# Eight extra 128x128 products in TensorE's routing part of an attention and mixture-of-experts kernel

**Profiler page.** How to read it: one execution, slowest core, us unless ns; L and a number is a source line. 1 busy time by engine, 2 the same in 40 slices (tenths; PEclk the granted TensorE clock), 3 DMA queues, 4 the chain that set the end, 5 groups by cost and what they waited for, 6 DMA issues and landing times.

```text
span 636.3 us, 19450 instructions
## 1 busy us (share of the span) xinstructions
PE 576.2 (91%) x4721; PEld 379.1 (60%) x4721; DVE 526.7 (83%) x1473; ACT 498.6 (78%) x1131; POOL 459.6 (72%) x815
## 2 busy tenths in 40 slices
PE   3899999999999999999999726999999999999762
PEld 2455555555555555555555413887888788787652
DVE  2889898898989898989898756888888888888576
ACT  3678887888787878787887626888888888888695
POOL 5688999999999999999999653756655555564233
PEclk9999999999999999999999955999999999999887
DMA  3010100001010101010020011222322331322034
GB/s 101 27 33 12 35 25 16 25 25 32 8 33 25 33 8 33 25 33 8 16 74 2 2 32 44 62 76 82 91 60 59 88 94 58 97 62 59 25 118 147
DMA packets 55583, 30.03 MB, mean 47 GB/s; under 512 B 4856, under 2 KB 54528, under 8 KB 55552
## 3 DMA queue, kind: packets, MB, share of 16 engines
q1 hardware_dynamic: 55120, 29.47, 15.9%
q10 hardware_dynamic: 432, 0.20, 0.1%
HBM read 13.00 MB, written 4.19 MB: 27 GB/s over the span
## 4 chain that ended last, share of the span: by engine, by line
PE 84%; ACT 5%; issue 4%; DVE 3%; POOL 2%; ACTq 1%; DVEq 1%; DMA 0%; POOLq 0%
PE scores_banks L350 12%; PE bank_pair L361 12%; PE bank_pair L374 7%; PE bank L387 6%; PE scores_banks L346 6%; PE scores_banks L475 5%; PE scores_banks L476 5%; PE scores_banks L477 5%; PE bank_pair L488 5%; PE bank_pair L490 5%; PE bank_pair L489 5%; PE bank L334 3%; PE bank L323 2%; ACT squares L693 2%; PE bank L327 2%
## 5 line engine op out<-in xcount | busy, mean ns | idle before, releaser
L1060 POOL TENSOR_TENSOR probs<-probs,row_sum_recip 128x512 f32<-128x512 f32 x128 | 133.6, 1044 | 19.7 <-DVE row_sum_recip L781 17.7
L582 ACT ACTIVATE probs<-scores_shifted 128x512 f32<-128x512 f32 x128 | 80.7, 631 | 52.0 <-DVE scores_shifted L775 50.7
L672 ACT ACTIVATE gelu<-scores_banks,b_expert 128x512 f32<-128x512 f32 x144 | 98.6, 691 | 27.8 <-PE scores_banks L477 21.9
L1109 POOL CAST gathered<-z_hi_lo (+1 forms) x114 | 45.5, 434 | 92.7 <-PE scores_banks L477 83.2
L765 DVE TENSOR_REDUCE row_max<-scores_banks 128x8 f32<-128x512 f32 x128 | 87.5, 683 | 24.4 <-PE scores_banks L350 24.3
L768 DVE TENSOR_REDUCE row_sum<-probs 128x8 f32<-128x512 f32 x128 | 87.1, 680 | 17.0 <-ACT probs L582 17.0
L891 DVE SCALAR_TENSOR_TENSOR zT_then_yT<-bank_pair,slot_weight,zT_then_yT x288 | 74.6, 283 | 17.3 <-issue 15.8
L591 ACT ACTIVATE probsT<-bank_pair 128x512 f32<-128x512 f32 x128 | 76.1, 595 | 14.6 <-PE bank_pair L361 13.6
L775 DVE TENSOR_TENSOR scores_shifted<-scores_banks,row_max 128x512 f32<-128x512 f32 x128 | 86.8, 678 | 0.0
L361 PE MATMUL bank_pair<-ident,probs 128*128 128x128 f32 x512 | 84.0, 286 | 2.0 <-POOL probs L1060 1.6
L350 PE MATMUL scores_banks<-k_by_head,qT 32*64 32x256 f32 x1024 | 85.5, 404 | 0.0
(11 more groups left out here) (165 smaller groups left out, 1167.3 us busy)
## 6 DMA issues: line engine op xcount, KB each, us to landing
gathered<-z_hi_lo SPq DMA_DIRECT2D x187, 64.0 KB, 1.8
x_res<-in_x SPq DMA_DIRECT2D x16, 256.0 KB, 2.7
ctxT_pair<-in_ctxT SPq DMA_DIRECT2D x32, 128.0 KB, 2.1
w_raw<-in_w SPq DMA_DIRECT2D x16, 256.0 KB, 3.1
out<-gelu SPq DMA_DIRECT2D x16, 256.0 KB, 2.2
gathered<-z_hi_lo ACTq DMA_DIRECT2D x3, 64.0 KB, 1.9
wq<-in_wq SPq DMA_DIRECT2D x1, 64.0 KB, 2.4
wk<-in_wk SPq DMA_DIRECT2D x1, 64.0 KB, 2.3
```

The lines of the kernel that those rows point to most:

```text
L672: nc.scalar.activation(G[:, c, :], bank[c][:, :], ACT.Gelu, bias=b1e).then_inc(a_g if c == 0 else a_gp, 1)
L1060: nc.gpsimd.tensor_tensor(pp, pp, RC[:, k % 2, :].unsqueeze(2).to_broadcast([128, 8, S]), ALU.mult).then_inc(g_norm, 1)
```

**Old kernel.**

- time, median of 3 runs: 638.81 us
- time of the profiled execution: 638.1 us
- its span: 636.3 us
- busy: TensorE, VectorE, ScalarE, GpSimd: 576.2, 526.7, 498.6, 459.6 us
- TensorE's share of the chain that ended last: 84%
- mean granted TensorE clock: 0.962 of full

**Computes.**

```python
# x, ctx: 128 sequences x 64 tokens x 128
x = x + xattn(layernorm(x), ctx, ctx, Wq, Wk, Wv, Wo)   # 16 heads of 8, causal
x = x + ffn(layernorm(x), W1, b1, W2, b2, Wr, br, gamma, beta)

def ffn(x, ...):
    rw = softmax(x.mean(axis=1) @ Wr + br)       # one routing decision per sequence, 8 experts
    tk_w, tk_i = top_k(rw, 2); tk_w = softmax(tk_w)
    h = gelu(x @ W1[e] + b1[e])                  # 128 -> 512
    expert_out = h @ W2[e] + b2[e]               # 512 -> 128
    out = sum over the two experts of tk_w * expert_out
    y = out + x
    return layernorm(y) * gamma + beta
```

**Modification.** Four products of the identity with a tile of ones, 128x128 in f32, are put on TensorE ahead of its wait for and load of the block bounds, and four more behind the product that broadcasts the slots' weights. They write the first 128 columns of a PSUM bank that the first layer's fourth chunk overwrites later; nothing reads them.

```diff
             pe.wait_ge(v_r, 4)
             nc.tensor.matmul(J0[0:1, 0:SLOTS], bcol[:, 0:1], OH[:, 0, :], start=True, stop=False)
             nc.tensor.matmul(J0[0:1, 0:SLOTS], bcol[:, 1:2], OHF, start=False, stop=True).then_inc(p_r, 1)
+            for n in range(4):
+                nc.tensor.matmul(bank[3][:, 0:128], ident[:, :], ones[:, :], start=True, stop=True)
             pe.wait_ge(v_st, 1)
             bounds = expert_bounds(mybir.EngineType.PE)
             pe.wait_ge(v_r, 5)
             nc.tensor.matmul(J1[:, 0:SLOTS], ones[:, :], OH[:, 1, :], start=True, stop=True).then_inc(p_r, 1)
+            for n in range(4):
+                nc.tensor.matmul(bank[3][:, 0:128], ident[:, :], ones[:, :], start=True, stop=True)
```

**Forecast.** TensorE was taken to wait where the change acts; the clock's roughly 2 us on the first block shrank, behind VectorE's wait for ScalarE's weights, to at most about 0.4, taken as 0.3: 638.5 us, range 637.6 to 640.0.

**Outcome.** The kernel needs nearly the same time, 0.26% less.

The changed kernel takes 637.38 us (median of 14 runs, 636.93 to 638.70); the kernel before, timed beside it, takes 639.14 us (14 runs, 638.48 to 639.75). The ratio is 0.9974, 95% interval 0.9966 to 0.9982: faster by 1.7 us, and by 1.2 to 2.2 us within the interval.

What follows compares the result with a forecast made beforehand.

Steps and rivals of the forecast that it cites:

- TensorE's holes: TensorE's idle stretches after the slot product, until L461 at 388.44 us, and after L461, 2.02 us until the first layer.
- at most 2.03: Time in us reckoned for four added 128-column products on TensorE, at most 0.51 us each.
- the clock would rise before or about 392 us: With TensorE busy from 384 us, its half clock was to rise then, saving roughly 2 us on the first block's products.
- little of it would survive: Before the second block, VectorE still waits for ScalarE's weights (399.78 us), leaving at most about 0.4 us, 0.3 taken.
- the path it looked at: ScalarE's weights at 399.78 us, then VectorE's split from 401.79 (0.42 us plus about 0.63), then TensorE's product of L488.
- The bound of 0.4 us: Most that could be gained: the L488 product at 403.25 us could not start before about 402.85.
- the end of the sum: The closing step for the whole kernel: a gain of at most about 0.4 us, taken as 0.3.
- its strongest rival: TensorE's sequencer cannot run ahead: L461 some 2 us later, second layer 1 to 2 us late, 640.2 us; slower: chance 0.10.

**Why the prediction was wrong.**

The prediction was 638.5 us, in a range of 637.6 to 640.0, with 0.77 for no change beyond 0.2%. The kernel took 637.38 us, 0.9974 of the time before (0.9966 to 0.9982).

**The main cause.** TensorE waited less for gathered tokens, because its 16 KB instruction transfers came at other times: four products ahead of the load of the block bounds are enough to move them. In the kernel before, four of the transfers ran into the last of the five DMAs that gather a block's tokens and stretched its landing from 1.8 us to between 2.9 and 3.2; the block's first layer started 0.42 us behind that landing each time, and TensorE lost 2.41 us at those four first layers. In the changed kernel the transfers met earlier DMAs of the gather and it lost 1.06. Over the ten traces taken, the stretch from the second block's second layer to the last product of the experts goes with these waits: it took 190.23 us with 2.38 us of waits at first layers and 187.40 with none, and without its waits it is 187.4 to 188.0 us in every trace. Two runs show that the main cause is not the clock: eight products put far ahead, with the first block at half clock, took 637.81 us, and the first four products alone, with the clock rising near 396 us, 637.20. A wait of TensorE for its own instructions does not fit: with one DMA of each gather given to GpSimd, so that the last lands early, the transfers still came 1.8 to 2.1 us ahead of the first layers and none of these waited. That kernel took 635.51 us without the added products (0.9938 of the kernel before, 0.9924 to 0.9952) and 635.69 with them (0.9934, 0.9918 to 0.9950), so that no gain of the products was left to see; but in the trace with them the clock had fallen again in the first block and the second came 1.2 us later than without them, so this pair supports the cause and does not show it alone.

**That both groups of products fit into TensorE's holes** held: the weights' broadcast started 3.51 us behind the slot product, before 3.46, and the four products took 1.60 us where at most 2.03 were reckoned. The bounds are loaded beside them.

**That the clock would rise before or about 392 us and take roughly 2 us off the first block's twelve products** held: it rose soon after 386 us, and the last of the twelve started 3.07 us earlier in the trace, 0.85 of which was there from the start.

**That little of it would survive, at most 0.4 us and likeliest 0.3,** held for the path it looked at: ScalarE's weights gate VectorE's split, and the second block's second layer stood 0.10 us nearer to the slot product. The bound of 0.4 us was too wide: it let the product start 1.05 us behind the start of VectorE's cast, and it started 1.47 us behind, 0.24 of it between the end of the subtraction and the product, which the sum left out.

**The step that failed is the end of the sum:** "The gain is at most about 0.4 us; I take 0.3". It took everything behind the second block as unchanged. That stretch went from 190.13 to 189.07 us, and to 188.80 in a second trace of the changed kernel. The prediction weighed the products by what they occupy on TensorE, and never as instructions that must be fetched, so it put at nothing the waits for gathered tokens, which fell by 1.35 us; its strongest rival, a bounds load that delays the products and the broadcast, did not occur.

**What stays open.** The traces give 1.06 and 1.33 us there, and the times differ by 1.7; executions of the changed kernel lie up to 1.8 us apart, those of another variant up to 4.8, and of each kernel but the changed one a single execution was profiled. Two further differences of the first two traces are not the products' doing as far as the runs show: the 0.85 us at the start came and went, and the first centring products took the longer 2.08 us also without the products, in the kernel with one DMA of the gather moved. The four products behind the broadcast alone left the transfers and the waits where they were (2.38 us) and were still faster, 0.9983 (0.9970 to 0.9996); the eight early products lost 1.77 us at the waits in the execution profiled while their median shows the whole gain; neither was explained. With semaphore increments in the place of the products the transfers moved and the waits fell to 1.05 us, but the increments put the second block 2.27 us later, and at 638.95 us (0.9988, 0.9979 to 0.9997) the time settles nothing. Why four products ahead of the load of the bounds move the transfers and four behind the broadcast do not is not shown. That the transfers are TensorE's own is inferred: they moved when its program alone was changed.

**What to carry to other kernels.**

Where a loop waits on a DMA that lands with a few tenths of a microsecond to spare, the length and order of an engine's program are a hidden parameter: added or removed instructions can move the instruction transfers onto or off that DMA, and the gain or loss then says nothing of what the instructions do. Test such a change with the same number of instructions put where they can't do their work, and with the disputed wait given slack. The slack is the better change here: moving one DMA of five to GpSimd brought 0.9938 (0.9924 to 0.9952), more than the products did, and left them no gain that these runs could show.

**What the runs showed of the hardware.**

- An instruction transfer of 16 KB took 0.9 to 1.2 us at the four places in the kernel before. It stretched the landing of a 64 KB gather DMA from 1.8 us to between 2.9 and 3.2 or, in the changed kernel, went with a longer issue of one of the next DMAs (1090 instead of 508 ns). One of 8 KB, on the instruction queue q14 at 498.3 us in the changed kernel, left the landing beside it at 1.8 us. The Trainium skill, "Runtime: NRT & Kernel Launch", section "Instruction fetch mechanics", has programs refilled in 16 KiB blocks over a DMA queue of the sequencer's own, with a cost "mostly hidden". The trace agrees on the size for q8 (four transfers during the experts, 0.07 MB), while q14 moved 0.06 MB in seven; the cost is not hidden here, as it falls on another queue's DMA and comes back to TensorE as waits of 0.41 to 0.81 us.
- A clock gained early can be lost again: in the one trace with the products and the shifted gather TensorE ran ahead, waited 1.18 us for VectorE, and had half the clock (0.50) in the slice 398 to 400 us, its products 0.43 us apart instead of 0.23. In both traces of the changed kernel it kept the full clock to the end of the experts.
- Sixteen semaphore increments on TensorE, ahead of the load of the bounds, put the broadcast 5.91 us behind the slot product instead of 3.46: by these numbers, an estimate of 0.15 us each.
